# Running the variance matmul one chunk ahead and turning w3 before the second scan, in a graph network's edge softmax

## The chip, the cores and the metric

One core of one Trainium2 chip runs the whole network as one program. The metric is the device time of an execution in microseconds. Five engines work side by side and meet only through semaphores: TensorE (PE), VectorE (DVE), ScalarE (ACT), GpSimd (POOL) and SyncE (SP, which only issues transfers here). Each engine takes its own instructions strictly in the order in which they are written; a wait holds up everything written behind it on that engine.

## The reference

Four graph layers with residual layer norms run over 3125 nodes of 64 features and 103125 edges sorted by destination. The diff is in the third layer (a point transformer), whose core is:

```
d = gelu(layer_norm(x @ Wd1 + bd1)); d = gelu(layer_norm(d @ Wd2 + bd2))   # x: 3 numbers for each edge
w1, w2, w3 = features @ W1, features @ W2, features @ W3
logits = w1[target] - w2[source] + d
e = exp(logits - segment_max(logits, target)[target])
a = e / segment_sum(e, target)[target]
out = segment_sum(a * (w3[source] + d), target)
```

The term w1[target] is the same for all edges of a target, so it drops out of the softmax and is left out of the logits here.

## The kernel before

The function `edge_softmax` walks over the edges in NCH = 101 chunks. One chunk is a plane of 128 partitions (64 features of two halves of the edge list) by BANK = 512 edges. Per chunk c = 2h + s (s is the parity, and picks one of two buffers):

- GpSimd gathers the rows of w2 and w3 of the source nodes with 8 indirect transfers (CT = 4 tiles, 2 halves) into `got`. It first waits for the indices of its chunk, which VectorE copies two chunks ahead (`indices`, L1988), and for the buffer to be free (`turned3`).
- TensorE turns them by 4 transposes each into the PSUM tiles `w2p` and `w3p` (`turn_in`), turns the results of the chunk before back through the PSUM tile `rp` in two pieces (`turn_out`, L1930), and turns a block of counts that a later stage needs (`turn_counts`, L1916). Three matmuls of 512 columns belong to d: `linear_a` (L1937), `linear_b` (L1943) and `variance` (L1948), the last with an averaging matrix on the squares `sq`.
- ScalarE computes what lies between them: `gelu1` behind linear_a, `square` behind linear_b, `root` (logarithm and exponential) behind variance, `gelu2` behind VectorE's `norm`; further the two exps of the softmax (`exps`), the row copies out of `rp` (`rows_to`, L2081) and the counts copy. It loads another function table twice a chunk.
- VectorE subtracts w2 from d (the logits, L2010), adds w3 to d (L2013), runs the running maximum as a scan (L2018), forms the inputs of the exps (L2023 to L2027), multiplies (L2030), and runs two decaying sums as scans: `s0` (L2033) and, behind `norm` of the next chunk, `s1` (L2038).
- SyncE loads attributes, penalties and counts, and stores rows, counts, logits and maxima.

The order of the work is written out by hand as one `step` for each engine. TensorE's step c before the change is: w2p's transposes of chunk c; a wait for s1 of chunk c - 1; w3p's transposes of chunk c; first half of turn_out(c - 1), which waits for both scans of c - 1; linear_b(c + 2); second half of turn_out(c - 1), which waits for the first row copy; variance(c + 1); turn_counts(c); linear_a(c + 3). ScalarE's step c is: rows_to(c - 1), exps(c), counts_to(c), root(c + 1), square(c + 2), gelu2(c + 1), gelu1(c + 3), table load.

PSUM has eight banks, all in use: w2p, w3p, rp, the counts, pa (linear_a), two of pb (linear_b) and pv (variance). So w2p, w3p, pa and pv are single buffers. VectorE wrote the sum w3 + d and its product with e back into w3p, and the scan s1 read it there; that is why the transposes into w3p of the next chunk waited for s1.

Of the kernel before, what the change touches and what calls it, by code (L numbers as in the profile page):

```python
# [6 lines left out]
P = 128  # L7
# [12 lines left out]
BANK = 512  # L20
# [3 lines left out]
ALU = mybir.AluOpType  # L24
# [1717 lines left out]
def edge_softmax(nc, d, k):  # L1742

    with ExitStack() as ctx:
        sb, ps, sem = tools(nc, ctx)
# [3 lines left out]
        dn = sb("es_dn", [P, 2, BANK])  # L1749
        pen = sb("es_pen", [P, 2, BANK], BF16)  # L1750
        lg = sb("es_lg", [P, 2, BANK])
        mx = sb("es_mx", [P, 2, BANK + 1])
        dec = sb("es_dec", [P, 2, BANK])
        e = sb("es_e", [P, 2, BANK])
        s0 = sb("es_s0", [P, 2, BANK])
        s1 = sb("es_s1", [P, 2, BANK])
        rows = sb("es_rows", [P, 2, CT, 2, ROW])
        w2p = ps("es_w2p", [P, BANK])
        w3p = ps("es_w3p", [P, BANK])
# [31 lines left out]
        def steps(eng, step):  # L1791

            step(0, 0, LAST)
            with eng.Fori(0, NCH // 2 - 2) as h:
                step(h, 1, LAST)
                step(h + 1, 0, LAST)
            for c in range(NCH - 4, NCH):
                step(c // 2, c % 2, LAST - c)

        with nc.Block() as block:  # L1800
# [96 lines left out]
            @block.tensor  # L1897
            def _(pe):
                def turn_in(h, s):
                    c = 2 * h + s  # L1900
                    pe.wait_ge(gathered[s], 16 * 2 * CT * (h + 1))
                    pe.wait_ge(lg_ready, c)
                    for t in range(CT):
                        last = nc.tensor.transpose(w2p[:, t * P:(t + 1) * P], got[:, s, t, 0:4 * F:2], k["ident"][:, :])  # L1904
                    last.then_inc(turned2, 1)
                    pe.wait_ge(s1_ready, c)
                    for t in range(CT):
                        last = nc.tensor.transpose(w3p[:, t * P:(t + 1) * P], got[:, s, t, 1:4 * F:2], k["ident"][:, :])  # L1908
                    last.then_inc(turned3[s], 1)

                def turn_counts(h, s):
                    c = 2 * h + s
                    pe.wait_ge(c_loaded[s], 16 * h + 16)
                    pe.wait_ge(c_copied, c)
                    for t in range((QT0, QT1)[s]):
                        last = nc.tensor.transpose(cp[:, t * P:(t + 1) * P], cin[:, s, t * P:(t + 1) * P], id16[:, :])  # L1916
                    last.then_inc(c_turned, 1)

                def turn_out(h, s, between):
                    c = 2 * h + s  # L1920
                    pe.wait_ge(s0_ready, c + 1)
                    pe.wait_ge(s1_ready, c + 1)
                    for t in range(CT):
                        if t == CT // 2:
                            between()
                        if t % 2 == 0:
                            pe.wait_ge(rows_out, 2 * c + t // 2 + 1)
                        to = rp[:, (t % 2) * 2 * P:(t % 2 + 1) * 2 * P].rearrange("p (h q f) -> p q h f", h=2, q=2)
                        for i, x in enumerate((s0, s1)):
                            last = nc.tensor.transpose(to[:, i, :, :], x[:, s, t * P:(t + 1) * P], k["ident"][:, :])  # L1930
                        if t % 2:
                            last.then_inc(rows_turned, 1)

                def linear_a(h, s):
                    pe.wait_ge(a_loaded[s], 16 * h + 16)
                    pe.wait_ge(geld1, 2 * h + s)
                    nc.tensor.matmul(pa[:, :], blk1[:, :], attr[:, s, :], start=True, stop=True).then_inc(lin_a, 1)  # L1937

                def linear_b(n, s, free):
                    pe.wait_ge(geld1, n + 1)  # L1940
                    if free is not None:
                        pe.wait_ge(normed, free)
                    nc.tensor.matmul(pb[:, s, :], blk2[:, :], d1[:, :], start=True, stop=True).then_inc(lin_b, 1)  # L1943

                def variance(n):
                    pe.wait_ge(sqd, n + 1)
                    pe.wait_ge(lned, n)
                    nc.tensor.matmul(pv[:, :], avg[:, :], sq[:, :], start=True, stop=True).then_inc(var, 1)  # L1948

                def step(h, s, left):  # L1950
                    c = 2 * h + s
                    turn_in(h, s)

                    def next_b():
                        if left >= 2:
                            linear_b(c + 2, s, c + 1)
                    if isinstance(c, int) and c == 0:
                        next_b()
                    else:
                        turn_out(h + s - 1, 1 - s, next_b)  # L1960
                    if left >= 1:
                        variance(c + 1)
                        turn_counts(h, s)
                    if left >= 3:
                        linear_a(h + 1 + s, 1 - s)
                linear_a(0, 0)
                linear_b(0, 0, None)
                linear_a(0, 1)
                variance(0)
                linear_b(1, 1, None)  # L1970
                linear_a(1, 0)
                pe.wait_ge(id_made, 1)
                steps(pe, step)
                turn_out(NCH // 2, 0, lambda: None)

            @block.vector
            def _(dve):
# [24 lines left out]
                def step(h, s, left):  # L2002
                    c = 2 * h + s
                    o = 1 - s
                    dve.wait_ge(geld2, c + 1)
                    dve.wait_ge(turned2, c + 1)

                    dve.wait_ge(gathered[s], 16 * 2 * CT * h + 16 * 2 * CT)
                    dve.wait_ge(tops_stored[s], 32 * h)
                    nc.vector.tensor_tensor(lg[:, s, :], dn[:, s, :], w2p[:, :], ALU.subtract).then_inc(lg_ready, 1)  # L2010
                    indices(h + 1, s)
                    dve.wait_ge(turned3[s], h + 1)
                    nc.vector.tensor_tensor(w3p[:, :], dn[:, s, :], w3p[:, :], ALU.add).then_inc(v3_ready, 1)  # L2013

                    dve.wait_ge(pen_loaded[s], 32 * h + 32)
                    nc.vector.tensor_copy(mx[:, s, 0:1], mx[:, o, BANK:BANK + 1]).then_inc(carry, 1)
                    dve.wait_ge(lg_ready, c + 1)
                    nc.vector.tensor_tensor_scan(mx[:, s, 1:BANK + 1], lg[:, s, :], pen[:, s, :],  # L2018
                                                 mx[:, o, BANK:BANK + 1], ALU.max, ALU.add).then_inc(max_ready, 1)
                    dve.wait_ge(carry, c + 1)  # L2020
                    dve.wait_ge(max_ready, c + 1)

                    nc.vector.tensor_tensor(dec[:, s, :], lg[:, s, :], mx[:, s, 0:BANK], ALU.subtract).then_inc(rise, 1)  # L2023
                    dve.wait_ge(rise, c + 1)
                    nc.vector.tensor_scalar(e[:, s, :], dec[:, s, :], 0.0, None, ALU.min).then_inc(e_in, 1)
                    dve.wait_ge(e_in, c + 1)
                    nc.vector.tensor_scalar(dec[:, s, :], dec[:, s, :], 0.0, None, ALU.max).then_inc(dec_in, 1)  # L2027
                    dve.wait_ge(e_ready, c + 1)
                    dve.wait_ge(v3_ready, c + 1)
                    nc.vector.tensor_tensor(w3p[:, :], e[:, s, :], w3p[:, :], ALU.mult).then_inc(ev_ready, 1)  # L2030
                    dve.wait_ge(dec_ready, c + 1)
                    dve.wait_ge(rows_turned, 2 * c)
                    nc.vector.tensor_tensor_scan(s0[:, s, :], dec[:, s, :], e[:, s, :], s0[:, o, BANK - 1:BANK],  # L2033
                                                 ALU.mult, ALU.add).then_inc(s0_ready, 1)
                    if left >= 1:
                        norm(c + 1, o)
                    dve.wait_ge(ev_ready, c + 1)
                    nc.vector.tensor_tensor_scan(s1[:, s, :], dec[:, s, :], w3p[:, :], s1[:, o, BANK - 1:BANK],  # L2038
                                                 ALU.mult, ALU.add).then_inc(s1_ready, 1)
                    dve.wait_ge(s0_ready, c + 1)  # L2040
                    dve.wait_ge(s1_ready, c + 1)
                steps(dve, step)

            @block.scalar
# [612 lines left out]
```

## Time and profile before

| | |
|---|---|
| median of 3 runs (lowest, highest) | 2904.34 us (2902.99, 2910.98) |
| the profiled execution: time, span | 2902.99 us, 2901.1 us |
| granted TensorE clock over the span | 0.745 |
| busy share of the span: PE, DVE, ACT, POOL | 65%, 74%, 63%, 34% |
| edge softmax stage: logits of the first chunk to those of the last | 1524.1 to 2578.5 us |
| busy in that stage (1054.5 us): PE, DVE, ACT, POOL | 758.8, 813.4, 884.5, 789.8 us |

The span is what the trace covers; the execution's time is 1.9 us more. A granted clock of 1.00 is TensorE's 2.4 GHz, 0.50 is 1.2 GHz, and values between are averages over a stretch.

### The profile page before, as it was taken

Reading aid. Unit: us, or ns where it says so; the run is one execution under the profiler, and the core shown is the slowest. Engines: PE = TensorE matmul, PEld = TensorE weight load, DVE = VectorE, ACT = ScalarE, POOL = GpSimd, SP = SyncE. Lnnn points to the kernel's source line nnn. Section 1 sums busy time; section 2 is a strip of 40 time slices with the busy share of each in tenths; the row PEclk is TensorE's granted clock in tenths of the full one; section 3 lists DMA queues with packets and bytes.
Section 4 is the critical chain, followed back from the end, with each engine's and each line's share of the span. In section 5 each row is a group of like instructions: output and inputs, shape, how many; then the busy total and the mean of one; then the engine's idle time right before and its main releaser. Section 6 shows DMA issues by size and latency. Waiting matters only on the chain. (4 is left out here: it accounts for less than half of the span.)

```text
span 2901.1 us, 37192 instructions
## 1 busy us (share of the span) xinstructions
PE 1890.2 (65%) x7042; PEld 1053.2 (36%) x7043; DVE 2141.3 (74%) x3760; ACT 1814.5 (63%) x2345; POOL 989.3 (34%) x985
## 2 busy tenths in 40 slices
PE   3466665497986666368847767776767677730746
PEld 1244443333332222122234434443444334420746
DVE  4698886699998678669827777777877787757334
ACT  0077777378886444269828888888888888840010
POOL 1011010000000011032217777777777777742000
PEclk8688887556566899779957677667776787665868
DMA  2044444134454799236515666666666676740716
GB/s 89 24 163 160 176 169 168 57 136 169 169 186 153 305 362 368 96 136 236 193 42 176 208 203 206 206 206 203 211 202 208 196 213 194 211 131 16 286 70 225
DMA packets 303359, 517.07 MB, mean 178 GB/s; under 512 B 40978, under 2 KB 239458, under 8 KB 290458
## 3 DMA queue, kind: packets, MB, share of 16 engines
q1 hardware_dynamic: 269402, 421.04, 41.6%
q0 software_dynamic: 26720, 54.65, 8.1%
q10 hardware_dynamic: 7200, 40.96, 3.7%
q8 instruction: 15, 0.25, 0.0%
q14 instruction: 22, 0.18, 0.0%
HBM read 282.58 MB, written 236.39 MB: 179 GB/s over the span
## 5 line engine op out<-in xcount | busy, mean ns | idle before, releaser
L1812 POOL DMA_INDIRECT es_got<-w,es_idx x808 | 800.3, 990 | 339.1 <-issue 316.0
L1411 PE MATMUL acc<-src_hot,dst_hot 128*128 128x401 f16 x1008 | 229.4, 394 | 129.7 <-DVE src_hot L1383 95.3
L1904 PE MATMUL es_w2p<-ident,es_got 128*128 128x128 f32 x404 | 101.5, 395 | 236.4 <-DMA es_got<-w,es_idx 236.4
L812 PE MATMUL pd_dn<-hT,pd_lhs 66*128 66x512 f32 (+1 forms) x350 | 233.1, 846 | 23.6 <-DVE pd_top L915 18.4
L1383 DVE TENSOR_SCALAR src_hot<-iota,col_key 128x400 f16<-128x400 f16 x1008 | 248.2, 320 | 0.0
L1411 PEld LDWEIGHTS acc<-src_hot,dst_hot 128*128 128x128 f16 x1008 | 149.5, 150 | 209.7 <-issue 189.9
L2081 ACT COPY es_rows<-es_rp 128x512 f32<-128x512 f32 x202 | 118.4, 586 | 163.2 <-PE es_rp L1930 162.3
L1930 PE MATMUL es_rp<-ident,es_s 128*128 128x128 f32 x808 | 201.6, 400 | 6.7 <-DVE es_s L2038 4.5
L1068 PE MATMUL ns_acc<-ns_w,ns_val 128*65 128x512 f32 (+1 forms) x350 | 156.2, 595 | 74.6 <-DVE ns_w L1028 74.6
L1930 PEld LDWEIGHTS es_rp<-ident,es_s 128*128 128x128 f32 x808 | 156.5, 209 | 126.9 <-ACT es_rows L2081 112.3
L1943 PE MATMUL en_pb<-en_d,blk 128*128 128x512 f32 x202 | 195.2, 1068 | 4.0 <-ACT en_d L2048 2.9
L1904 PEld LDWEIGHTS es_w2p<-ident,es_got 128*128 128x128 f32 x404 | 68.1, 215 | 318.1 <-issue 295.3
L1068 PE MATMUL ss_acc<-ss_w,ss_val 128*65 128x512 f32 (+1 forms) x350 | 146.1, 564 | 37.2 <-DVE ss_w L1619 24.6
L2010 DVE TENSOR_TENSOR es_lg<-es_dn,es_w2p 128x512 f32<-128x512 f32 x101 | 69.4, 687 | 133.8 <-ACT es_dn L2063 89.4
L1047 ACT ACTIVATE ns_z<-ns_z,cc 128x1536 f32<-128x1536 f32 (+1 forms) x50 | 81.4, 1629 | 130.7 <-DVE ns_z L1020 130.7
L1440 ACT COPY cbuf<-acc 128x401 f32<-128x401 f32 x200 | 98.4, 492 | 95.4 <-issue 48.0
L812 PEld LDWEIGHTS pd_dn<-hT,pd_lhs 66*128 66x128 f32 x350 | 98.4, 289 | 164.2 <-issue 107.7
L797 POOL COPY pd_lhs<-hT 66x128 f32 (+1 forms) x25 | 25.6, 1052 | 366.9 <-PE pd_dn L812 306.0
L1479 POOL COPY deg_part<-cbuf 128x4 f32 x50 | 36.5, 731 | 332.1 <-ACT cbuf L1440 332.1
L1908 PE MATMUL es_w3p<-ident,es_got 128*128 128x128 f32 x404 | 100.3, 393 | 56.0 <-DVE es_s L2038 55.3
L1020 DVE TENSOR_TENSOR ns_z<-ns_near,toprow 128x1536 f32<-128x1536 f32 (+1 forms) x50 | 91.4, 1829 | 55.9 <-DMA ns_near<-near 55.9
L2067 ACT ACT_TABLE_LOAD x102 | 130.9, 1283 | 1.8
(500 smaller groups left out, 4659.5 us busy)
## 6 DMA issues: line engine op xcount, KB each, us to landing
rows<-es_rows SPq DMA_DIRECT2D x202, 256.0 KB, 2.8
counts_part<-cbuf SPq DMA_DIRECT2D x50, 800.0 KB, 3.7
near<-pd_out SPq DMA_DIRECT2D x25, 1600.0 KB, 6.2
ns_near<-near SPq DMA_DIRECT2D x25, 1600.0 KB, 10.0
ns_cnt<-counts_part SPq DMA_DIRECT2D x25, 1600.0 KB, 6.8
ss_cnt<-counts_part SPq DMA_DIRECT2D x25, 1600.0 KB, 6.6
n_ct<-turned ACTq DMA_DIRECT2D x50, 800.0 KB, 6.2
lg_plane<-es_lg SPq DMA_DIRECT2D x101, 256.0 KB
```

The costliest lines, as they stand in the source:

```text
L812: nc.tensor.matmul(dn[:, i, 0:w], lhs[:, s, :], k["hT"][0:W66, 0, a:a + w], start=True, stop=True).then_inc(prods, 1)
L1068: last = nc.tensor.matmul(acc[0:W65, i, 0:w], val[:, s, :], w_[:, s, a:a + w], start=False, stop=False, skip_group_check=True)
L1383: TS(src_hot[:, s, i, 0:PART].unsqueeze(1), k["iota16"][:, 0:PART].unsqueeze(1), k["col_key"][:, bass.ds(BATCH * b + i, 1)], None, ALU.is_ ...
L1411: last = nc.tensor.matmul(flat[:, bass.ds(places[i], PART + 1)], dst_hot[:, s, :, i], src_hot[:, s, i, 0:PART + 1], start=False, stop=Fals ...
L1440: nc.scalar.copy(cbuf[:, s, i, 0:PART + 1], acc[:, bank, 0:PART + 1]).then_inc(drained[s], 1)
L1812: pool.indirect_dma_start(got[:, s, t, half * 2 * F:(half + 1) * 2 * F], None, d["w23"], bass.IndirectOffsetOnAxis(ap=idx[:, s, half, t:t ...
L1904: last = nc.tensor.transpose(w2p[:, t * P:(t + 1) * P], got[:, s, t, 0:4 * F:2], k["ident"][:, :])
L1908: last = nc.tensor.transpose(w3p[:, t * P:(t + 1) * P], got[:, s, t, 1:4 * F:2], k["ident"][:, :])
L1930: last = nc.tensor.transpose(to[:, i, :, :], x[:, s, t * P:(t + 1) * P], k["ident"][:, :])
L1943: nc.tensor.matmul(pb[:, s, :], blk2[:, :], d1[:, :], start=True, stop=True).then_inc(lin_b, 1)
L2067: nc.scalar.preload_act_table_set("natural_log_exp_and_others")
L2081: nc.scalar.copy(rows[:, s, 2 * j:2 * j + 2, :, :].rearrange("p t h w -> p (t h w)"), rp[:, :])\
```

## The change

Two new SBUF tiles take w3 + d (`v3`) and its product with e (`ev`), so that w3p is free as soon as the addition has read it; the transposes into w3p now wait for the addition of the chunk before and no longer for its second scan. In TensorE's step, linear_a moves ahead of turn_counts, and the variance comes last and belongs to chunk c + 2, not c + 1; one variance is added ahead of the loop. The other engines keep their order.

```diff
--- before.py
+++ after.py
@@ -1749,9 +1749,11 @@
         dn = sb("es_dn", [P, 2, BANK])
         pen = sb("es_pen", [P, 2, BANK], BF16)
         lg = sb("es_lg", [P, 2, BANK])
+        v3 = sb("es_v3", [P, 2, BANK])
         mx = sb("es_mx", [P, 2, BANK + 1])
         dec = sb("es_dec", [P, 2, BANK])
         e = sb("es_e", [P, 2, BANK])
+        ev = sb("es_ev", [P, 2, BANK])
         s0 = sb("es_s0", [P, 2, BANK])
         s1 = sb("es_s1", [P, 2, BANK])
         rows = sb("es_rows", [P, 2, CT, 2, ROW])
@@ -1903,7 +1905,7 @@
                     for t in range(CT):
                         last = nc.tensor.transpose(w2p[:, t * P:(t + 1) * P], got[:, s, t, 0:4 * F:2], k["ident"][:, :])
                     last.then_inc(turned2, 1)
-                    pe.wait_ge(s1_ready, c)
+                    pe.wait_ge(v3_ready, c)
                     for t in range(CT):
                         last = nc.tensor.transpose(w3p[:, t * P:(t + 1) * P], got[:, s, t, 1:4 * F:2], k["ident"][:, :])
                     last.then_inc(turned3[s], 1)
@@ -1958,17 +1960,19 @@
                         next_b()
                     else:
                         turn_out(h + s - 1, 1 - s, next_b)
-                    if left >= 1:
-                        variance(c + 1)
-                        turn_counts(h, s)
                     if left >= 3:
                         linear_a(h + 1 + s, 1 - s)
+                    if left >= 1:
+                        turn_counts(h, s)
+                    if left >= 2:
+                        variance(c + 2)
                 linear_a(0, 0)
                 linear_b(0, 0, None)
                 linear_a(0, 1)
                 variance(0)
                 linear_b(1, 1, None)
                 linear_a(1, 0)
+                variance(1)
                 pe.wait_ge(id_made, 1)
                 steps(pe, step)
                 turn_out(NCH // 2, 0, lambda: None)
@@ -2010,7 +2014,7 @@
                     nc.vector.tensor_tensor(lg[:, s, :], dn[:, s, :], w2p[:, :], ALU.subtract).then_inc(lg_ready, 1)
                     indices(h + 1, s)
                     dve.wait_ge(turned3[s], h + 1)
-                    nc.vector.tensor_tensor(w3p[:, :], dn[:, s, :], w3p[:, :], ALU.add).then_inc(v3_ready, 1)
+                    nc.vector.tensor_tensor(v3[:, s, :], dn[:, s, :], w3p[:, :], ALU.add).then_inc(v3_ready, 1)
 
                     dve.wait_ge(pen_loaded[s], 32 * h + 32)
                     nc.vector.tensor_copy(mx[:, s, 0:1], mx[:, o, BANK:BANK + 1]).then_inc(carry, 1)
@@ -2027,7 +2031,7 @@
                     nc.vector.tensor_scalar(dec[:, s, :], dec[:, s, :], 0.0, None, ALU.max).then_inc(dec_in, 1)
                     dve.wait_ge(e_ready, c + 1)
                     dve.wait_ge(v3_ready, c + 1)
-                    nc.vector.tensor_tensor(w3p[:, :], e[:, s, :], w3p[:, :], ALU.mult).then_inc(ev_ready, 1)
+                    nc.vector.tensor_tensor(ev[:, s, :], e[:, s, :], v3[:, s, :], ALU.mult).then_inc(ev_ready, 1)
                     dve.wait_ge(dec_ready, c + 1)
                     dve.wait_ge(rows_turned, 2 * c)
                     nc.vector.tensor_tensor_scan(s0[:, s, :], dec[:, s, :], e[:, s, :], s0[:, o, BANK - 1:BANK],
@@ -2035,7 +2039,7 @@
                     if left >= 1:
                         norm(c + 1, o)
                     dve.wait_ge(ev_ready, c + 1)
-                    nc.vector.tensor_tensor_scan(s1[:, s, :], dec[:, s, :], w3p[:, :], s1[:, o, BANK - 1:BANK],
+                    nc.vector.tensor_tensor_scan(s1[:, s, :], dec[:, s, :], ev[:, s, :], s1[:, o, BANK - 1:BANK],
                                                  ALU.mult, ALU.add).then_inc(s1_ready, 1)
                     dve.wait_ge(s0_ready, c + 1)
                     dve.wait_ge(s1_ready, c + 1)
```

## Rows read from the trace of the kernel before

**Rows 1.** The page's costliest groups: GpSimd's gathers.

```profile
L1812 POOL DMA_INDIRECT es_got<-w,es_idx x808 | 800.3, 990 | 339.1 <-issue 316.0
```

**Rows 2.** Busy time of each engine in the edge softmax stage.

```profile
core 0: us, PE busy (x) PEld busy (x) DVE busy (x) ACT busy (x) POOL busy (x), PEclk, DMA share, GB/s
...
1524.00:2578.50 1054.50, 758.78 (x2835) 456.89 (x2836) 813.37 (x1300) 884.50 (x1198) 789.82 (x798) 0.73 0.68 202
```

**Rows 3.** GpSimd's waits in the stage: total us, times, longest.

```profile
POOL es_got L1812 <- issue: 236.6, 722, 3.1
POOL es_got L1812 <- DVE es_idx L1988: 23.1, 76, 0.3
```

**Rows 4.** Timeline of VectorE, 1999.2 to 2000 us: start, duration, instruction, idle.

```profile
1999.26 0.69 DVE L2010 TENSOR_TENSOR es_lg<-es_dn,es_w2p 128x512 f32<-128x512 f32 x1 [0.96 <-ACT es_dn L2063]
```

**Rows 5.** Timeline of all engines, 2000 to 2024 us, two chunks.

```profile
2002.22 0.69 DVE L2023 TENSOR_TENSOR es_dec<-es_lg,es_mx 128x512 f32<-128x512 f32 x1
...
2002.55 1.06 PE L1948 MATMUL en_pv<-en_sq,avg 128*128 128x512 f32 x2
...
2003.45 0.55 PE L1916 MATMUL es_cp<-es_id,es_cin 128*128 128x128 bf16 x7
...
2004.07 0.70 DVE L2030 TENSOR_TENSOR es_w3p<-es_e,es_w3p 128x512 f32<-128x512 f32 x1 [0.23 <-ACT es_e L2072]
...
2004.50 0.94 POOL L1812 DMA_INDIRECT es_got<-w,es_idx  x1 [0.30 <-issue]
2004.69 1.28 DVE L2033 TENSOR_TENSOR_SCAN es_s<-es_dec,es_s,es_e 128x512 f32<-128x512 f32 x1
...
2006.39 0.74 PE L1904 MATMUL es_w2p<-ident,es_got 128*128 128x128 f32 x4 [1.34 <-DMA es_got<-w,es_idx]
2006.51 0.67 ACT L2053 ACTIVATE en_sq<-en_pb,pc 128x512 f32<-128x512 f32 x1
...
2007.30 1.27 DVE L2038 TENSOR_TENSOR_SCAN es_s<-es_dec,es_s,es_w3p 128x512 f32<-128x512 f32 x1
...
2008.63 0.74 PE L1908 MATMUL es_w3p<-ident,es_got 128*128 128x128 f32 x4 [1.49 <-DVE es_s L2038]
...
2009.70 0.69 DVE L2010 TENSOR_TENSOR es_lg<-es_dn,es_w2p 128x512 f32<-128x512 f32 x1 [1.13 <-ACT es_dn L2063]
...
2013.05 0.59 ACT L2081 COPY es_rows<-es_rp 128x512 f32<-128x512 f32 x1 [1.18 <-PE es_rp L1930]
...
2016.67 0.67 ACT L2053 ACTIVATE en_sq<-en_pb,pc 128x512 f32<-128x512 f32 x1
...
2016.70 1.13 PE L1904 MATMUL es_w2p<-ident,es_got 128*128 128x128 f32 x4 [1.44 <-DMA es_got<-w,es_idx]
...
2019.70 0.69 DVE L2010 TENSOR_TENSOR es_lg<-es_dn,es_w2p 128x512 f32<-128x512 f32 x1 [0.96 <-ACT es_dn L2063]
...
2020.57 1.91 PE L1943 MATMUL en_pb<-en_d,blk 128*128 128x512 f32 x2
...
2022.27 1.01 PE L1930 MATMUL es_rp<-ident,es_s 128*128 128x128 f32 x4
...
2023.32 0.59 ACT L2081 COPY es_rows<-es_rp 128x512 f32<-128x512 f32 x1 [1.28 <-PE es_rp L1930]
```

**Rows 6.** Timeline of all engines, 2143 to 2145 us.

```profile
2142.92 1.13 PE L1904 MATMUL es_w2p<-ident,es_got 128*128 128x128 f32 x4 [4.01 <-DMA es_got<-w,es_idx]
...
2143.84 1.06 PE L1908 MATMUL es_w3p<-ident,es_got 128*128 128x128 f32 x4
...
2144.34 0.69 DVE L2010 TENSOR_TENSOR es_lg<-es_dn,es_w2p 128x512 f32<-128x512 f32 x1 [1.54 <-PE es_w2p L1904]
```

**Rows 7.** Busy time by engine and granted clock, one us each.

```profile
2005.00:2006.00 1.00, 0.06 (x1) 0.00 (x0) 0.97 (x1) 0.97 (x3) 0.69 (x2) 1.00 1.05 305
...
2016.00:2017.00 1.00, 0.30 (x2) 0.31 (x3) 0.44 (x2) 0.97 (x3) 0.97 (x1) 0.64 1.11 341
2017.00:2018.00 1.00, 0.82 (x4) 0.42 (x3) 1.00 (x2) 0.98 (x2) 0.70 (x1) 0.50 1.01 350
```

## The prediction

> **What bounds the kernel now.** I read the busy time by stage first. The stage that the diff touches, the edge softmax, runs from 1524.0 to 2578.5 us, 1054.5 us for 100 intervals of one chunk, 10.54 us each; there ScalarE is busy 884.5 us, VectorE 813.4 us, TensorE 758.8 us, and TensorE's granted clock is 0.73 [rows 2]. None is full, so busy shares do not settle it. The rest of the span (2901.1 - 1054.5 = 1847 us) is code that the diff leaves alone.
>
> The reader is to look at the waits of GpSimd next. It issues eight gathers a chunk. In the 1054.5 us it is busy 789.8 us with 798 of them and waits 259.7 us (236.6 + 23.1), together 1049.5 us, 99.5% of the stage [rows 2, 3]. The usual wait is the 0.30 us between two issues [rows 5]; 23.1 us in 76 waits fell ahead of a chunk's first gather, at most 0.3 us each, so the indices never held it up for longer. So GpSimd's issue work is full from end to end: a faster TensorE cannot by itself shorten this stage.
>
> Then the timeline of two chunks, for what nearly ties with it. VectorE's logits (L2010) start at 1999.26, 2009.70 and 2019.70 [rows 4, 5]: 20.44 us for two chunks, 10.22 us each, so the 10.54 contains some 0.3 us of pauses. In that stretch the logits wait for ScalarE's second GELU, not for TensorE. From the logits to the end of ScalarE's square (L2053) it takes 2007.18 - 1999.26 = 7.92 us in one parity and 2017.34 - 2009.70 = 7.64 us in the other, mean 7.78 us: max scan, exps, counts, logarithm, exponential, square. Then table load, GELU, next logits. This ring of VectorE and ScalarE closes in 10.22 us. The TensorE has slack: before w2p it waits 1.34 and 1.44 us for gathered rows to land, and before w3p 1.49 us for the scan of the chunk before [rows 5].
>
> **The change part by part.** *Tiles.* The add, the multiply and the second scan no longer use the PSUM tile w3p for their results. The nearest rows: the multiply with a PSUM operand takes 0.70 us, the subtraction with all three in SBUF 0.69 us; the scan with a PSUM operand 1.27 us, the scan all in SBUF 1.28 us [rows 5]. Net 0.00 us, bounds -0.01 and +0.01 us per instruction, 3 instructions, 101 chunks: at most 3 us even if none were covered. The counts of instructions do not change.
>
> *w3p turns earlier.* Their wait for the second scan goes (up to 1.49 us of TensorE's idle time), replaced by a wait for an add one chunk back, long over. The scan's wait moves to the turn-out, which starts later anyway. What gates TensorE's next link, linear_b, is the first GELU; what gates the second half of the turn-out is ScalarE's first row copy. The gain on the path that sets the end is 0, both because the logits wait for the GELU and because GpSimd is full. If that cover were gone it could be 0.7 us, four transposes.
>
> *linear_a before the counts.* It moves ahead of the counts and the variance. SyncE loads the attribute chunk a whole chunk ahead of use, so this makes nothing wait; the counts' turn has 1.06 us of variance taken from ahead of it and about as much of linear_a (the same 512 columns) put there, so its copy on ScalarE is not later. Cost 0, bounds -0.1 and +0.1 us a chunk. What SyncE has behind linear_a (attribute load, then row stores) keeps its order.
>
> *variance(c + 2) in place of variance(c + 1), last in the step.* This is the part that costs. Before, the variance ran in the middle of the step and its square was a chunk old. Now the square of c + 2 is computed by ScalarE in this very step, and TensorE's queue is in order: it stands at `wait sqd` until 2017.34 in the timeline's terms, where it went on at 2016.70. Behind it stand w2p and w3p of the next chunk, the turn-out, linear_b, linear_a and the counts. VectorE's logits wait for w2p; behind the logits stand the copies of indices on which GpSimd's next gathers wait, SyncE's store of the logits, and the scan and exps from which ScalarE gets to the next square. A new ring closes: square, variance, w2p, logits, square. Its four links between square and logits:
> - from a release to TensorE's first matmul: scan over at 2008.57, matmul 2008.63, 0.06 us
> - the variance, two passes of 512 columns fp32 as in linear_b: at the low clock 2022.27 - 2020.57 = 1.70 us, at the high one 2003.45 - 2002.55 = 0.90 us
> - w2p, four transposes to the last one's end: low 1.13 us, high 0.74 us
> - from w2p's end (2144.05) to the logits (2144.34): 0.29 us [rows 5, 6]
>
> Low: 0.06 + 1.70 + 1.13 + 0.29 = 3.18; with 7.78 the ring is 10.96 us. High: 1.99; ring 9.77 us, less than 10.22, so it costs nothing. A second ring goes through the turn-out: at the low clock throughout, 0.06 + 1.70 + three groups of transposes at 0.92 (2143.84 - 2142.92) + linear_b 1.70 + second turn-out to row copy 1.05 (2023.32 - 2022.27) = 7.27, and from that copy to the square's end 4.29 (2017.34 - 2013.05): 11.56 us. If the clock rises by linear_b it drops below 10.96 and does not count.
>
> Which clock? Behind today's pause ahead of w2p it goes both ways: it was still at 1.00 in 2005 to 2006, where the pause began, but fell in 2016 to 2017, with TensorE busy 0.30 us, and stood at 0.50 (1.2 GHz) in 2017 to 2018 [rows 7]. The new pause is longer. TensorE runs out of work at 2005.05 and 2015.26 (w2p's start less its wait), the squares end at 2007.18 and 2017.34: 2.1 us, and up to 3.0 us as the variance's 0.90 us is no longer done ahead of it. The variance comes straight behind. I take the low level there in 7 chunks of 10, and low through linear_b as well in 2 of 10: 0.7 x 10.96 + 0.3 x 10.22 + 0.2 x (11.56 - 10.96) = 7.67 + 3.07 + 0.12 = 10.86 us.
>
> The pauses are not added on top: a ring of 10.86 us leaves GpSimd (1049.5 us, pauses included, for 798 / 8 = 99.75 chunks: 10.52 us each) idle, so a late landing is absorbed. The prologue's variance(1) is one matmul more before the loop and one less in it, about 1 us, nothing net.
>
> **Operands in SBUF and GpSimd.** The scan L2033 reads two SBUF tensors already, and the gather issued over its start took 0.94 us, the shortest value there is [rows 5]. So I count nothing for the multiply and the second scan, which now read two. The Trainium skill, SBUF — State Buffer, section Who interferes with whom, says that a VectorE instruction with two SBUF inputs contends with GpSimd's reads through an interface they share; applied to gather issues that would make GpSimd slower and speak against this change. By that rule the time would be that of the third rival below; the row is against it.
>
> **Sum.** 100 x 10.86 = 1086 us for the stage against 1054.5: +32 us. The profiled execution had 2903.0 us (span 2901.1), so 2935 us; the median of the runs shown is 1.3 us above it: 2936 us.
>
> **Rivals.**
> 1. *The clock is low through the whole chain.* For it: linear_b, in the midst of TensorE's work, ran at the low level in the chunk shown (1.91 us for its pair). Against: TensorE's work is now in one piece. 100 x 11.56 = 1156, +101 us: 3005 us.
> 2. *No change.* The clock is high where TensorE comes out of the pause, the ring is 9.77 us and GpSimd stays the bound at what it has. For it: w2p ran fast (0.74 us) behind a pause of 1.34 us. Time 2904 us. It decides when variance plus w2p take under 10.22 - 7.78 - 0.35 = 2.09 us.
> 3. *GpSimd gets slower* by contention with the instructions that now read two SBUF tensors. Its mean issue is 0.990 us against 0.94 undisturbed [rows 1, 5]; as much again, 0.05 x 8 = 0.40 us, on 10.54 is +40 us if nothing else is slower: 2944 us.
> 4. *Faster.* The issues of the gathers fall to their undisturbed 0.94 us, because VectorE's instructions fall otherwise on them: 808 x 0.05 = 40 us, of which the 10.22 us ring lets 1054.5 - 1022 = 32 us through: 2872 us. It needs a mean issue below 0.979 us to be 9 us. Against it: VectorE's instructions are the same in number and kind.
>
> **How the numbers follow.** A measurement can tell about 0.3%, 8.7 us. The forecast has 0.58, rival 1 0.13, rival 2 0.17, rival 3 0.03, rival 4 0.09. Slower 0.74, same 0.17, faster 0.09. The range runs from just under no change, 2899, to 3000 us, nearly rival 1; each end leaves about one in ten out.
>
> **What would show it.** In the changed profile: TensorE waits for ScalarE's square (en_sq) ahead of L1948's matmul in nearly every chunk, 1 us or more; the wait of w2p for gathered rows (1.34 us a chunk) is gone; VectorE's logits wait for w2p, no longer for the GELU; GpSimd's first gather of a chunk waits for the indices by some 0.4 us; logits 10.9 us apart, and in clean stretches no longer 10.44 and 10.00; the granted clock at 0.50 on the variance. I am wrong if the logits still wait for the GELU (rival 2), if exps wait for row copies (rival 1), or if GpSimd's mean issue moves off 0.99 us (rivals 3 and 4). What could overturn the sum as a whole is that TensorE does more per us once its work is in one piece.

## The result and the profile after

The changed kernel took 2953.4 us (median of 4 runs, 2951.35 to 2956.76) against 2904.61 us: +49 us where +32 us was forecast. The ratio over all runs of both kernels is 1.016, interval 1.0142 to 1.0177. It is slower, inside the range.

The profiled execution's span went from 2901.1 to 2949.4 us. Measured between the starts of the first and the last logits, the stage now runs from 1527.8 to 2625.3 us, 1097.5 us against 1054.4: +43.1 of the +48.3 us. The other 5 us lie ahead of and behind it, in code that is the same; the first logits of the kernels below started anywhere from 1515.6 to 1538.8 us, so a difference of that size there says nothing. The stage in the windows view, to be put beside [rows 2] (columns: window, length, busy us and count of PE, PEld, DVE, ACT and POOL, granted clock, DMA share, GB/s):

```profile
1527.80:2625.30 1097.50, 726.03 (x2835) 444.36 (x2835) 807.69 (x1301) 887.86 (x1197) 831.97 (x798) 0.78 0.66 194
```

The same work took VectorE and ScalarE the same time, TensorE less (758.8 to 726.0 us, at a higher clock), and GpSimd more: 789.8 to 832.0 us for 798 gathers. The page's group for them, beside [rows 1], and then the waits from 1524 to 2628 us, beside [rows 3] (engine, waiting line, releaser, total us, times, longest):

```profile
L1814 POOL DMA_INDIRECT es_got<-w,es_idx x808 | 842.5, 1043 | 340.5 <-issue 331.6
```

```profile
DVE es_lg L2014 <- PE es_w2p L1906: 184.0, 97, 5.0
...
DVE es_lg L2014 <- ACT es_dn L2067: 4.8, 4, 2.3
...
PE en_pv L1950 <- ACT en_sq L2057: 349.1, 99, 4.4
PE es_w2p L1906 <- DMA es_got<-w,es_idx: 20.9, 10, 4.9
...
POOL es_got L1814 <- issue: 253.1, 772, 3.4
...
POOL es_got L1814 <- DVE es_idx L1992: 8.8, 29, 0.3
```

Two of the same waits in the stage before:

```profile
PE es_w2p L1904 <- DMA es_got<-w,es_idx: 236.4, 100, 7.2
...
DVE es_lg L2010 <- ACT es_dn L2063: 89.4, 84, 2.3
```

TensorE stands 349.1 us in 99 waits for ScalarE's square, and the logits wait for w2p 97 times where they waited for the GELU 84 times. The wait of w2p for gathered rows is nearly gone (10 times in place of 100). All three are as forecast in the main. Two signs are not: GpSimd's mean issue of 1043 ns (990 before) was the mark of rivals 3 and 4, and GpSimd's first gather of a chunk does not wait 0.4 us for the indices (the 29 waits put down to them last at most 0.3 us). One turn of the ring, in the timeline after:

```profile
1993.29 0.69 DVE L2014 TENSOR_TENSOR es_lg<-es_dn,es_w2p 128x512 f32<-128x512 f32 x1 [3.37 <-PE es_w2p L1906]
...
2000.37 0.67 ACT L2057 ACTIVATE en_sq<-en_pb,pc 128x512 f32<-128x512 f32 x1
...
2001.16 2.07 PE L1950 MATMUL en_pv<-en_sq,avg 128*128 128x512 f32 x2 [2.95 <-ACT en_sq L2057]
...
2003.03 1.06 PE L1906 MATMUL es_w2p<-ident,es_got 128*128 128x128 f32 x4
...
2004.39 0.69 DVE L2014 TENSOR_TENSOR es_lg<-es_dn,es_w2p 128x512 f32<-128x512 f32 x1 [1.95 <-PE es_w2p L1906]
```

Logits to the square's end 7.75 us, 0.12 to the variance, 1.87 to w2p, 1.06 to its end, 0.30 to the logits: 11.10 us. This is a slow turn. Over all chunks the variance's start to w2p's takes 1.6 us in the mean, 1.8 or more in about half of them, and the five links then add up to 10.8 us. The clock in one-us windows of this turn, to be put beside [rows 7]:

```profile
1998.00:1999.00 1.00, 0.21 (x4) 0.04 (x1) 1.00 (x2) 1.00 (x2) 0.69 (x2) 1.00 0.42 111
1999.00:2000.00 1.00, 0.00 (x0) 0.00 (x0) 0.83 (x1) 0.97 (x3) 0.69 (x2) 0.73 1.05 309
2000.00:2001.00 1.00, 0.00 (x0) 0.00 (x0) 0.51 (x1) 1.00 (x2) 0.70 (x2) 0.50 1.11 334
2001.00:2002.00 1.00, 0.84 (x1) 0.50 (x2) 1.00 (x2) 0.98 (x2) 0.94 (x1) 0.50 1.04 390
2002.00:2003.00 1.00, 1.00 (x2) 0.23 (x1) 0.44 (x1) 0.99 (x2) 0.76 (x1) 0.50 1.13 334
```

TensorE does nothing from 1999 to 2001, the clock falls from 1.00 to 0.50 (1.2 GHz) in that pause, and variance and w2p run at the low level.

### The profile page after: what moved, and what is told of

Same layout as the page of the kernel before. It is cut to its first block and busy times, and to the rows that moved or that the text cites. A ratio compares the mean times of both kernels' runs of the same rounds, so it can differ in the third digit from the quotient of the medians.

```text
span 2949.4 us, 37096 instructions
## 1 busy us (share of the span) xinstructions
PE 1851.5 (63%) x7042; PEld 1039.3 (35%) x7043; DVE 2135.1 (72%) x3760; ACT 1819.6 (62%) x2345; POOL 1009.8 (34%) x985
## 5 line engine op out<-in xcount | busy, mean ns | idle before, releaser
L1814 POOL DMA_INDIRECT es_got<-w,es_idx x808 | 842.5, 1043 | 340.5 <-issue 331.6
L1950 PE MATMUL en_pv<-en_sq,avg 128*128 128x512 f32 x202 | 179.2, 984 | 349.1 <-ACT en_sq L2057 349.1
L812 PE MATMUL pd_dn<-hT,pd_lhs 66*128 66x512 f32 (+1 forms) x350 | 211.8, 778 | 32.8 <-DVE pd_top L915 27.5
L1950 PEld LDWEIGHTS en_pv<-en_sq,avg 128*128 128x128 f32 x202 | 40.3, 249 | 368.1 <-issue 355.1
L1932 PE MATMUL es_rp<-ident,es_s 128*128 128x128 f32 x808 | 161.2, 336 | 6.8 <-DVE es_s L2042 4.5
L1932 PEld LDWEIGHTS es_rp<-ident,es_s 128*128 128x128 f32 x808 | 130.6, 181 | 78.8 <-ACT es_rows L2085 62.1
L812 PEld LDWEIGHTS pd_dn<-hT,pd_lhs 66*128 66x128 f32 x350 | 90.5, 266 | 158.7 <-issue 96.8
L797 POOL COPY pd_lhs<-hT 66x128 f32 (+1 forms) x25 | 6.7, 296 | 378.0 <-PE pd_dn L812 313.2
L1945 PE MATMUL en_pb<-en_d,blk 128*128 128x512 f32 x202 | 130.2, 731 | 1.3 <-ACT en_d L2052 1.3
```

What stands on the lines that cost most here:

```text
L812: nc.tensor.matmul(dn[:, i, 0:w], lhs[:, s, :], k["hT"][0:W66, 0, a:a + w], start=True, stop=True).then_inc(prods, 1)
L1814: pool.indirect_dma_start(got[:, s, t, half * 2 * F:(half + 1) * 2 * F], None, d["w23"], bass.IndirectOffsetOnAxis(ap=idx[:, s, half, t:t ...
```

## The experiments

Every ratio below is against the kernel before, run on the same chip beside it. The first four separate the order, the tiles, the variance's place and the clock.

**The tiles without the order.** In the changed kernel TensorE's order was put back, and the prologue's variance(1) taken out:

```diff
+                    if left >= 1:
+                        variance(c + 1)
+                        turn_counts(h, s)
                     if left >= 3:
                         linear_a(h + 1 + s, 1 - s)
-                    if left >= 1:
-                        turn_counts(h, s)
-                    if left >= 2:
-                        variance(c + 2)
```

> The changed kernel with TensorE's order as before: the new SBUF tiles and w3p's shorter wait alone. Theory (the variance at the end of the step costs everything): 2904 us, within 0.3% of before, logits 10.22 us apart in clean stretches. Rival (GpSimd contends with instructions that now read two SBUF tensors): about 2940 us, with a mean gather issue above 1.00 us.

Measured: 2911.85 us, ratio 1.003 (1.0004 to 1.0056); mean gather issue 1.001 us. That is about 9 us: hardly more than nothing, and not rival 3's +40 us.

**The order without the tiles.** The new order and the prologue's variance(1) on the code before, with w3p and its wait as they were.

> The kernel before with TensorE's new order alone, old tiles and w3p's wait for the second scan. Theory: as slow as the changed kernel, 2953 us within 0.3%, TensorE waiting some 3.3 us a chunk for the square; the scan of the chunk before is over 1.4 us after the square, ahead of w3p's start, so the old wait costs nothing there. Rival (the tiles cost): about 2920 us.

Measured: 2927.71 us, ratio 1.0075 (1.005 to 1.01), less than half of the change. The theory that the order is everything fell here.

**The variance one place later.** In the changed kernel, variance(c + 2) goes behind w2p's transposes of the next step:

```diff
                     last.then_inc(turned2, 1)
+                    if late is not None:
+                        late()          # variance(c + 1) in step c, for c >= 1
                     pe.wait_ge(v3_ready, c)
...
-                    if left >= 2:
-                        variance(c + 2)
```

> The changed kernel with variance(c + 2) one place later, behind w2p's transposes of the next step. The ring of square, variance, w2p, logits is then open. Theory: 2904 us within 0.5%, the logits wait for ScalarE's GELU again. Rival (the variance's early place or GpSimd costs, not w2p behind it): stays above 2940 us.

Measured: 2892.4 us, ratio 0.9969 (0.9949 to 0.9989). The logits wait for the GELU again, as the waits of VectorE and TensorE in this kernel's stage show:

```profile
DVE es_lg L2017 <- ACT es_dn L2070: 97.6, 94, 2.1
...
DVE es_lg L2017 <- PE es_w2p L1906: 16.7, 7, 3.6
```

```profile
PE es_w2p L1906 <- DMA es_got<-w,es_idx: 202.6, 99, 6.7
PE en_pv L1952 <- ACT en_sq L2060: 71.9, 41, 2.2
```

The wait for the square is still there 41 times, but w2p is no longer behind it. So the harm of the new order came from w2p's transposes standing behind that one wait.

**Filler in the pause.** In the changed kernel:

```diff
                     if left >= 2:
+                        pe.wait_ge(lg_ready, c + 1)
+                        for t in range(12):
+                            nc.tensor.transpose(w2p[:, t % CT * P:(t % CT + 1) * P], k["ident"][:, :], k["ident"][:, :])
                         variance(c + 2)
```

> The changed kernel with 12 transposes of the identity into w2p ahead of the variance, where TensorE waits some 3.3 us for the square: work that fills the pause and computes nothing that is used. Theory (the low granted clock on the variance and w2p is about 0.8 us of the ring): clock near 1.00 there, variance 0.9 us, logits some 10.2 to 10.4 us apart, 2905 to 2925 us. Rival (the ring's price is waits and not the clock): 2953 us or more.

Measured: 2915.12 us (2901.72 to 2927.49), ratio 1.0038 (1.0014 to 1.0062). The granted clock of the stage is 0.93 in place of 0.78. One turn with filler, timeline, then the window in which the variance starts:

```profile
1880.14 1.12 PE L1950 MATMUL en_pv<-en_sq,avg 128*128 128x512 f32 x2 [1.75 <-ACT en_sq L2060]
...
1881.09 0.63 PE L1906 MATMUL es_w2p<-ident,es_got 128*128 128x128 f32 x4
```

```profile
1880.00:1881.00 1.00, 0.86 (x2) 0.50 (x3) 1.00 (x2) 0.98 (x2) 0.72 (x1) 1.00 0.95 329
```

The variance takes 0.95 us in place of 1.87 and w2p 0.63 in place of 1.06. More work made the kernel faster, 1.0038 for 1.016. So most of the price of the ring is the clock. The filler raised it for all of TensorE's work, not for these two groups alone.

The next three test who bounds the kernel before.

**The counts copy out of the ring.** On the kernel before, ScalarE's step becomes:

```diff
-                        rows_to(h + s - 1, 1 - s)
+                        rows_to(h + s - 1, 1 - s, lambda: counts_to(h + s - 1, 1 - s))
                     exps(h, s)
                     if left >= 1:
-                        counts_to(h, s)
                         root(c + 1)
```

where `rows_to` calls it between its two copies. The same move was then made in the changed kernel, and in the changed kernel with TensorE's old order.

> The kernel before with ScalarE's counts copy (0.8 us) moved out of the stretch from the exps to the square into its wait of 1.2 us between the two row copies, one step later. Theory A (the ring of VectorE and ScalarE, 10.22 us, bounds the kernel before): the ring becomes some 9.5 us, GpSimd's eight undisturbed issues of 1.245 us, 9.96 us, bound instead; 2875 to 2885 us. Theory B (what my prediction said: GpSimd is full from end to end at 10.33 us): no change, 2904 us.

> The changed kernel with the same move of the counts copy. Theory (the ring through the square bounds it): 0.6 to 0.7 us less for each chunk, 65 us less if nothing else bounds, 2885 to 2900 us. Rival (the changed kernel is bound by GpSimd, whose issues grew from 0.99 to 1.04 us): 2953 us.

> The new tiles and w3p's shorter wait with TensorE's old order, and the counts copy moved. Theory: as the kernel before with the counts copy moved, within 0.3%, since w3p's old wait cost nothing. Rival: w3p's wait for the second scan becomes the bound once the ring is shorter, and this kernel is 5 to 20 us faster than that one.

Measured: 2949.68 us (ratio 1.0142, 1.0092 to 1.0191), 3006.5 us (1.0354, 1.0309 to 1.0399) and 2998.05 us (1.0312, 1.0268 to 1.0356). All three expectations missed: the move brings the square's end from 7.7 to 7.9 us behind the logits to 6.9 to 7.0 us, and yet each kernel is slower. GpSimd's issues show why, one row of the group view for each of the three kernels, in this order:

```profile
L1812 POOL DMA_INDIRECT es_got<-w,es_idx x808 | 838.7, 1038 | 350.4 <-issue 343.7 <-DVE es_idx L1988 6.7
```

```profile
L1814 POOL DMA_INDIRECT es_got<-w,es_idx x808 | 896.2, 1109 | 346.4 <-issue 338.8 <-DVE es_idx L1992 7.6
```

```profile
L1814 POOL DMA_INDIRECT es_got<-w,es_idx x808 | 882.8, 1093 | 347.3 <-issue 331.8 <-DVE es_idx L1990 15.5
```

Once VectorE and ScalarE are quicker, the gathers set the pace. On the kernel before, the move takes w2p's wait for gathered rows from 236.4 to 393.0 us, and 34 of the 100 intervals between logits last 11.6 us or more, where 7 did. An issue takes 1038 ns where it took 990, as it depends on which VectorE instruction it falls: 76 issues start 1.5 to 2.25 us behind the logits, where 23 did, and those take 1.2 to 1.9 us. And the new tiles, which cost 9 us above, cost 48 us here (2998.05 against 2949.68).

**Which tile.** On the kernel before with the counts copy moved (2949.68 us), v3 alone (the multiply reads two SBUF tensors and writes PSUM) and ev alone (the multiply reads PSUM, the second scan reads two SBUF tensors):

```diff
-                    nc.vector.tensor_tensor(w3p[:, :], e[:, s, :], w3p[:, :], ALU.mult).then_inc(ev_ready, 1)
+                    nc.vector.tensor_tensor(w3p[:, :], e[:, s, :], v3[:, s, :], ALU.mult).then_inc(ev_ready, 1)   # v3 alone
...
+                    nc.vector.tensor_tensor(ev[:, s, :], e[:, s, :], w3p[:, :], ALU.mult).then_inc(ev_ready, 1)   # ev alone
```

> The kernel before with the counts copy moved (2950 us, mean gather issue 1.036 us), and of the new tiles only v3: the multiply reads two SBUF tensors, its product stays in PSUM, the second scan reads it there. If two SBUF inputs hold up GpSimd at the multiply: issues that start about 5 us behind the logits go from 0.94 to 1.08 us, and the time rises by 20 us or more. If it is the scan: no change from 2950 us.

> The same with only ev: the multiply reads PSUM and writes SBUF, the second scan reads two SBUF tensors. If two SBUF inputs hold up GpSimd at the scan: issues that start 8.5 to 9.2 us behind the logits lengthen and the time rises. If it is the multiply alone: no change from 2950 us. Both together had 2998 us and a mean issue of 1.09 us.

Measured: v3 alone 2941.92 us, ratio 1.0143 (1.0097 to 1.0188), no dearer than with neither tile (1.0142); ev alone 2991.3 us, ratio 1.0295 (1.0255 to 1.0335), as dear as both (1.0312). The timelines show the hold itself. First the kernel before with the counts copy moved and neither tile, then the one with ev, a gather issue 0.50 us behind the start of the second scan:

```profile
1538.89 1.27 DVE L2038 TENSOR_TENSOR_SCAN es_s<-es_dec,es_s,es_w3p 128x512 f32<-128x512 f32 x1
1539.39 0.94 POOL L1812 DMA_INDIRECT es_got<-w,es_idx  x1 [0.30 <-issue]
```

```profile
1541.00 1.28 DVE L2039 TENSOR_TENSOR_SCAN es_s<-es_dec,es_s,es_ev 128x512 f32<-128x512 f32 x1
1541.50 1.53 POOL L1813 DMA_INDIRECT es_got<-w,es_idx  x1 [0.31 <-issue]
```

An issue at the same distance takes 0.94 us beside a scan that has one input in PSUM, and 1.53 us beside one that reads two SBUF tensors. The held issues start 7.5 to 8.25 us behind the logits, not 8.5 to 9.2 as expected. The multiply does it too, for less: issues that start 5.0 to 5.25 us behind the logits, over the multiply's end, average 1.07 us with v3 alone (100 of them) and 0.94 us with ev alone (96). So with v3 alone the hold came as expected and the 20 us did not: the sum of all issues did not grow (831.8 us against 838.7).

The last three ran together on another chip. The first two are the variance's new place and the filler with the old tiles, the third is the change again.

> TensorE's order of the changed kernel with the variance behind w2p, on the old tiles (w3p in PSUM, its wait for the second scan). If the SBUF tiles cost time through GpSimd, this is 8 us or more faster than the same order on the new tiles (ratio below 0.994 against 0.997). If they don't, it is the same, 0.997.

> The order alone on the old tiles, with 12 idle transposes ahead of the variance. If the clock on variance and w2p is the ring's price and the tiles' price is another, both are gone here: 2895 to 2908 us. If the order alone is held by something else than the clock: 2925 us as without the filler.

> The changed kernel once more, on the same chip as the runs beside it. Theory (tiles cost, order costs, and they add up to more than either): 2950 us, ratio 1.016, above the order alone, 1.0075. Rival (the order alone differed by chip): near 2930 us.

Measured: the variance behind w2p on the old tiles 2891.87 us, ratio 0.9963 (0.9951 to 0.9975), the fastest of all, but not told apart from 0.9969 on the new tiles, so the first expectation missed; the order with filler on the old tiles 2902.96 us, ratio 1.000 (0.9978 to 1.0021): with a high clock (0.94 over the stage) the order costs nothing; the change again 2953.48 us, ratio 1.0164 (1.0132 to 1.0196), the same on another chip.

**All pairs that differ by the tiles.** The price of the tiles follows the length of GpSimd's issues. The sum of the 808 issues, in the profiled execution, and the time of the kernel, from the ratios, grow by this much:

| pair | issues, us | time, us |
|---|---|---|
| old order | +8 | +9 |
| new order with filler | +11 | +11 |
| variance behind w2p | -1 | +2 |
| counts copy moved | +44 | +48 |
| counts copy moved, v3 alone | -7 | 0 |
| counts copy moved, ev alone | +45 | +44 |
| new order (order alone, change) | +14 | +25 |

The intervals of the ratios leave each time open by 7 to 19 us to either side. Only in the last pair (9 us to either side), where TensorE's ring sets the pace, does the time grow by more than the issues beyond that.

## Why the prediction was right or wrong

**TensorE's block and the new ring: right.** The queue stops at the square, w2p comes late, the logits wait for it. Predicted low ring 10.96 us, measured 11.10 in the turn shown: the variance took 1.87 us from its start to w2p's, not 1.70, w2p 1.06 and not 1.13, the link from ScalarE 0.12 and not 0.06. The clock did not choose between two levels for the whole group, as 7 chunks low and 3 high had it: w2p ran low in 96 chunks (about 1.1 us), and the variance fully low in about half. Leaving out the intervals of 11.6 us and more, the logits are 10.77 us apart with the order alone (all 100) and 10.79 us with the change (91 of 100), beside 10.33 us before (93 of 100); 10.86 was forecast as the mean. In the profiled execution the order alone had a stage of 1077.5 us where the sum said 1086. That the low clock is most of its price is shown by the filler: 1.0075 becomes 1.000 on the old tiles, 1.016 becomes 1.0038 on the new ones.

**Operands in SBUF at no cost: wrong, and this is the step that failed.** I had the bound right for VectorE's own time (0.68 to 0.69 us and 1.28 us after), but put GpSimd's part at nothing by one issue beside the all-SBUF scan L2033 in [rows 5]. That issue began 0.19 us ahead of its scan; the held ones begin behind the scan's start. The trace before had six issues that started 0.5 to 0.75 us behind that scan's start, and they took 1.43 to 1.50 us:

```profile
1540.35 1.28 DVE L2033 TENSOR_TENSOR_SCAN es_s<-es_dec,es_s,es_e 128x512 f32<-128x512 f32 x1
...
1540.90 1.48 POOL L1812 DMA_INDIRECT es_got<-w,es_idx  x1 [0.30 <-issue]
```

The issue that I cited also lies over the multiply, 5.24 us behind the logits, and it is the one that the change holds: issues that start 5.0 to 5.25 us behind the logits take 0.94 us with the order alone (93) and 1.08 us with the change (99). The second scan, so dear with the counts copy moved, holds little in the changed kernel, as it mostly runs between two issue starts: the nine issues that start 0.75 to 1.0 us behind its start average 1.14 us. The Trainium skill, SBUF — State Buffer, section Who interferes with whom, had the rule that I set aside; the runs agree with it (0.94 against 1.53 us). Tiles alone cost 0.3%, about 9 us, the order alone 0.75%, about 22 us, both 1.6%, about 47 us: some 16 us, with an interval of 12 us to either side, come only from the two together.

**The pauses absorbed: wrong on the new tiles, right on the old.** In each trace GpSimd pauses between two issues every 112 issues, 7 times in the stage. Here is the fourth pause, first with the order alone, then with the change:

```profile
2121.40 1.76 POOL L1812 DMA_INDIRECT es_got<-w,es_idx  x1 [0.82 <-DVE es_idx L1990]
2124.57 0.94 POOL L1812 DMA_INDIRECT es_got<-w,es_idx  x1 [1.41 <-issue]
```

```profile
2130.13 0.94 POOL L1814 DMA_INDIRECT es_got<-w,es_idx  x1 [2.83 <-issue]
```

With the order alone GpSimd had run so far ahead that the first gather of a chunk waited 0.35 to 0.82 us 24 times, as in the row above for its indices. Leaving out the first four chunks and the last, the last issue of a chunk ended 7.2 to 10.0 us before the chunk's logits, the pauses were 1.4 to 1.8 us, and no chunk was late (w2p waited once for rows, 3.3 us). With the change it ended 4.1 to 6.6 us before from the third chunk on, the pauses were 2.4 to 3.4 us, and w2p waited 10 times, 20.9 us; the 9 long intervals (12.84 us on average) are together 18 us above 10.79. That is the size of what comes from the two together. Before the change 7 long intervals were 21 us above 10.33. So the stage's +43 us are +46 for the turn of the ring and -3 for the pauses, and with the order alone +44 and -21. The forecast of 1086 us for the stage was 11.5 us short: it had the ring's mean 0.07 us too long (7 us) and the late chunks at nothing (18 us), and the two misses partly cancel, which is luck.

A chain of causes fits the rows. An issue that starts 1.5 to 2.25 us behind the logits is held until 3.44 us behind them, the end of the subtraction (L2027 here), in 76 of 76 cases with the change and in all 23 before:

```profile
2101.09 1.87 POOL L1814 DMA_INDIRECT es_got<-w,es_idx  x1 [0.30 <-issue]
2102.32 0.69 DVE L2027 TENSOR_TENSOR es_dec<-es_lg,es_mx 128x512 f32<-128x512 f32 x1
```

That makes 63 issues over 1.3 us with the order alone and 70 with the change (22 before), so it does not separate the two. What does is the 0.14 us at the multiply in each chunk. Eight issues at the mean of 1.026 us and eight gaps of 0.30 are 10.61 us with the order alone, 0.16 us under the turn of 10.77; at 1.043 us they are 10.74, only 0.05 us under 10.79. Over the 14 chunks between two pauses that is an estimated lead of 2.2 us against 0.7 us. That the hold at the multiply causes the missing lead is argued from this, not shown by a run of its own; which of the maximum's scan and the subtraction holds the issue in the rows above stays open too.

**GpSimd full from end to end: half right.** It was the bound for a shorter ring: quicker neighbours did not help. The 99.5% also counted the pauses as work. But its 990 ns are not its own work. 808 issues at the undisturbed 0.94 us and a gap of 0.30 would be 9.92 us a chunk, and the variance behind w2p did gain 11 us, as fewer issues were held: the mean is 0.976 us, and the sum of the 808 issues is 11 us less. Nor do the 76 waits of [rows 3] fall on the first gather of a chunk, as I read them. Counted in eights, they fall on the fourth to sixth, and the first mostly starts 5.2 to 6.5 us behind the logits two chunks back, long after the copy of its indices.

**w3p's earlier turn is worth nothing: right as far as tried.** With the variance behind w2p the old tiles with the old wait (0.9963) and the new tiles with the short one (0.9969) cannot be told apart; nor can ev alone with the old wait (1.0295) and both tiles with the short one (1.0312). That linear_a's move alone costs nothing was not tried.

**Rivals.** Low through the whole chain: no, linear_b ran at mixed clocks (42 of its 101 pairs took under 1.15 us, 10 over 1.75) and the exps waited for VectorE (84 times, 56.4 us) and not for row copies. No change and faster: no. GpSimd slower: it was given 3 in 100 and +40 us; as a mechanism it was real, beside the forecast and not in place of it.

## What to carry to other kernels

On an in-order queue, a matmul moved forward must be placed by what stands behind it: here the same variance cost 0.75% last in the step, ahead of the next w2p, and right behind w2p it beats both kernels (2891.9 us, 0.4% under the kernel before). When an operand goes from PSUM to SBUF, count for each VectorE instruction how many SBUF tensors it reads, and if GpSimd is near the bound, look at the lengths of GpSimd's issues by where they start against VectorE's instructions, over all chunks; one undisturbed issue proves nothing. If an engine's issues grow when its neighbours get faster, its busy time is partly waiting.

## What the runs showed of the hardware

A gather issue of GpSimd takes 0.94 us undisturbed. Started 0.50 us behind the start of a 1.28 us scan of VectorE with two SBUF inputs it takes 1.53 us, and one that starts 1.5 to 2.25 us behind the logits ends with the subtraction, after up to 1.9 us. GpSimd pauses every 112 of these issues, for 1.4 to 4.6 us, in all 14 traces. Twelve transposes that compute nothing, put into TensorE's pause, raised the stage's granted clock from 0.78 to 0.93 and the ratio down from 1.016 to 1.0038.
